# The blocks of queries placed by VectorE in eight halves instead of by ScalarE in four pieces

### What is the reference?

```python
def step(S, inp):
    k, v, q, beta = inp
    kn = k / (jnp.linalg.norm(k, axis=-1, keepdims=True) + 1e-06)
    retrieved = jnp.einsum('bhij,bhj->bhi', S, kn)
    delta = v - retrieved
    S = jnp.tanh(beta[..., None] * S + delta[..., None] * kn[..., None, :])
    Sq = jnp.einsum('bhij,bhj->bhi', S, q)
    out = Sq * jax.nn.silu(Sq)
    return (S, out)
S_final, outs = jax.lax.scan(step, S0, (k_all, v_all, q_all, beta_all))
...
x = x + 0.5 * _L0_ffn_ref(_layernorm(x, axis=-1), ...)
x = x + _L0_attn_ref(_layernorm(x, axis=-1), ...)
x = x + 0.5 * _L0_ffn_ref(_layernorm(x, axis=-1), ...)
```

### What does the change do?

`place_queries` goes from ScalarE to VectorE. A piece was one group g of all 64 steps in time and is now one group of 32, so there are eight instead of four. The first four (half 0) stand in slots 115, 119, 123 and 127 of the iteration that prepares the block, the other four (half 1) in slots 3, 7, 19 and 23 of the next; before, the four stood in slots 3, 7, 11 and 15 there. The counts that TensorE waits for follow.

```diff
--- before.py
+++ after.py
@@ -134,7 +134,7 @@
 INPUTS_DVE = (83, 84, 87, 91, 103, 107, 108, 111)
 INPUTS_PE = (92, 94, 98, 102)
 INPUTS_ACT = (93, 97, 101, 107, 111, 115, 119)
-QUERIES_PE, QUERIES_ACT = 112, (3, 7, 11, 15)
+QUERIES_PE, QUERIES_DVE = 112, ((-13, -9, -5, -1), (3, 7, 19, 23))
 PLACE_V = {2: ((1, 0), (1, 1))} | {STARTS[r] - 6 + 2 * b: ((r, b),) for r in range(2, NGRP) for b in range(B)}
 
 GD, GT, GA = 11, 3, 3
@@ -397,7 +397,7 @@
                     pe.wait_ge(ga, (p + 1) * GA)
                     if p == LAST_TILE_PASS:
                         pe.wait_ge(pa, TILES * PA)
-                        pe.wait_ge(queries_placed, TILES * G)
+                        pe.wait_ge(queries_placed, 2 * TILES * G)
                 if deep(p) == 2:
                     pe.wait_ge(gated, p * EC + e - 1)
                 elif e >= deep(p) or p > 0:
@@ -444,7 +444,7 @@
                 elif n == 3:
                     pe.wait_ge(pa, k * PA + 2)
                     if k >= 1:
-                        pe.wait_ge(queries_placed, G * k)
+                        pe.wait_ge(queries_placed, 2 * G * k)
                     pe.matmul(kq_ps[:, 0:M], XP[:], WK[:], start=True, stop=True).then_inc(pt, 1)
                 elif n == 4:
                     for h in range(2):
@@ -470,8 +470,8 @@
 
             def ask(j, b):
 
-                if b == 0:
-                    pe.wait_ge(queries_placed, G * (j + 1))
+                if b % PER_HALF == 0:
+                    pe.wait_ge(queries_placed, G * (2 * j + b // PER_HALF + 1))
                 if b % PER_HALF == 0 and j + b > 0:
                     pe.wait_ge(sq_taken, 4 * (2 * j + b // PER_HALF))
                 pe.wait_ge(turned_copied, 2 * (j * NBATCH + b + 1))
@@ -588,19 +588,6 @@
                 act.copy(ST[:, b % 2, 2 * half:2 * half + 2, :].rearrange("p i m -> p (i m)"),
                          turned_ps[:, 256 * half:256 * half + 256]).then_inc(turned_copied, 1)
 
-            def place_queries(j, g):
-
-                act.wait_ge(queries_up, j + 1)
-                if j >= 2:
-                    act.wait_ge(asked, (j - 1) * NBATCH)
-                else:
-                    act.wait_ge(query_blocks_cleared, 1)
-                    act.wait_ge(mask_built, 1)
-                b, rows = g // 2, slice(STEPS * (g // 2), STEPS * (g // 2) + STEPS)
-                act.activation(QBLK[rows, j % 2, :, g, :],
-                               kq_ps[rows, :].rearrange("p (s b t) -> p t s b", b=B, t=STEPS)[:, :, :, b], ACT.Identity,
-                               scale=MASK[rows, g % 2:g % 2 + 1]).then_inc(queries_placed, 1)
-
             def cell_inputs(k, n):
                 if n == 1:
                     act.wait_ge(pt, k * PT + 1)
@@ -680,9 +667,6 @@
                 for n in range(PA):
                     if there(k) and slot == INPUTS_ACT[n]:
                         cell_inputs(k, n + 1)
-                for g in range(G):
-                    if there(k - 1) and slot == QUERIES_ACT[g]:
-                        place_queries(k - 1, g)
 
             def iteration(k):
                 if k == 1:
@@ -912,6 +896,20 @@
                 dve.wait_ge(decayed_done[h], j * STEPS + t + 1)
                 dve.tensor_tensor(UU[:, h, :, :], QS[:, h, :, :], WT[:, h, :, :], ALU.subtract).then_inc(u_done, 1)
 
+            def place_queries(j, half, g):
+
+                dve.wait_ge(queries_up, j + 1)
+                if j >= 2:
+                    dve.wait_ge(asked, (j - 1) * NBATCH)
+                else:
+                    dve.wait_ge(query_blocks_cleared, 1)
+                    dve.wait_ge(mask_built, 1)
+                b, rows = g // 2, slice(STEPS * (g // 2), STEPS * (g // 2) + STEPS)
+                steps = slice(HALF * half, HALF * half + HALF)
+                dve.tensor_scalar(QBLK[rows, j % 2, steps, g, :],
+                                  kq_ps[rows, :].rearrange("p (s b t) -> p t s b", b=B, t=STEPS)[:, steps, :, b],
+                                  MASK[rows, g % 2:g % 2 + 1], None, ALU.mult).then_inc(queries_placed, 1)
+
             def cell_product(j, half):
                 steps = slice(HALF * half, HALF * half + HALF)
                 dve.wait_ge(osilu_done, 2 * j + half + 1)
@@ -932,6 +930,11 @@
                     cell_product(k - 1, 0)
                 if ffns(k + 1):
                     route_all(k + 1, route_slots(k)[0], slot)
+                for j in (k - 1, k):
+                    for half in range(2):
+                        for g in range(G):
+                            if there(j) and 2 * STEPS * k + slot == absolute(j, QUERIES_DVE[half][g]):
+                                place_queries(j, half, g)
                 for n in range(PD):
                     if there(k) and slot == INPUTS_DVE[n]:
                         cell_inputs(k, n + 1)
```

### What does the profiler show before the change?

One profiled execution on the slowest core, in us unless ns is written; L12 is line 12 of the kernel. 1 busy time (PEld: TensorE's weight loads), 2 busy tenths in 40 slices (PEclk: granted clock), 3 DMA queues, 4 the chain that ended last, 5 costly groups with the idle time before them and its releaser, 6 DMA issues.

```text
span 1595.5 us, 40618 instructions
## 1 busy us (share of the span) xinstructions
PE 1316.4 (83%) x8252; PEld 1143.1 (72%) x8252; DVE 1485.0 (93%) x14446; ACT 1400.0 (88%) x5827; POOL 50.6 (3%) x60
## 2 busy tenths in 40 slices
PE   6678888888888888888888888888888888888877
PEld 6568877776767767676777767777776767777776
DVE  4699999999999999999999999999999999998883
ACT  3698899999999999899999999999999989988782
POOL 0000000000000000000000000000000000000000
PEclk9797699999999999999999999999999999988797
DMA  6504013040401305040130504013050401304000
GB/s 134 115 3 109 6 37 80 5 114 5 103 12 33 85 5 114 5 104 11 34 84 5 114 5 108 8 36 83 5 114 5 103 12 30 87 3 114 3 3 2
DMA packets 43500, 81.28 MB, mean 51 GB/s; under 512 B 23856, under 2 KB 32880, under 8 KB 37104
## 3 DMA queue, kind: packets, MB, share of 16 engines
q1 hardware_dynamic: 43248, 78.67, 22.1%
HBM read 75.43 MB, written 3.21 MB: 49 GB/s over the span
## 4 chain that ended last, share of the span: by engine, by line
DVE 69%; issue 11%; ACT 11%; PE 8%; POOL 0%; DVEq 0%; POOLq 0%; ACTq 0%
DVE PR L894 24%; DVE UU L913 15%; DVE WT L907 10%; DVE HG L852 7%; DVE QS L902 7%; ACT QS L644 4%; DVE DEL L894 3%; ACT SR L651 3%; PE acc_ps L429 1%; PE up L408 1%; ACT HS L552 1%; PE up L409 1%; ACT ST L588 1%; ACT QBLK L600 1%; PE asked_ps L480 1%
## 5 line engine op out<-in xcount | busy, mean ns | idle before, releaser
L894 DVE CUSTOM_DVE_ANT_0 PR<-SR,KB 128x33 f32<-128x33 f32 x4096 | 616.6, 187 | 14.1 <-ACT SR L651 7.6
L651 ACT ACTIVATE SR<-UU 128x64 f32<-128x64 f32 x2048 | 523.7, 256 | 78.1 <-DVE UU L913 33.1
L644 ACT ACTIVATE QS<-SR,BN 128x32 f32<-128x32 f32 x2048 | 551.2, 318 | 23.6
L408 PE MATMUL up<-XT,WU 128*128 128x256 f32 (+1 forms) x1152 | 369.6, 404 | 182.9 <-DVE HG L852 179.4
L913 DVE TENSOR_TENSOR UU<-QS,WT 128x64 f32<-128x64 f32 x2048 | 447.9, 219 | 25.3 <-ACT QS L644 11.6
L907 DVE TENSOR_TENSOR WT<-KB,DEL 128x64 f32<-128x64 f32 x2048 | 444.3, 217 | 1.3
L408 PEld LDWEIGHTS up<-XT,WU 128*128 128x128 f32 x1152 | 184.1, 201 | 258.4 <-DVE HG L852 251.4
L429 PE MATMUL acc_ps<-WD,HG 128*128 128x128 f32 x2048 | 339.0, 282 | 9.7 <-DVE HG L852 8.3
L429 PEld LDWEIGHTS acc_ps<-WD,HG 128*128 128x128 f32 x2048 | 315.9, 196 | 37.4 <-DVE HG L852 16.6
L894 DVE DVE_READ_ACCUMULATOR2_ANT DEL<- 128x1 f32 x4096 | 332.5, 81 | 0.6 <-issue 0.5
L409 PE MATMUL up<-CT,SEL 128*128 128x256 f32 (+1 forms) x1152 | 320.8, 362 | 0.0
(11 more groups left out here) (100 smaller groups left out, 638.7 us busy)
## 6 DMA issues: line engine op xcount, KB each, us to landing
KB<-key_rows SPq DMA_DIRECT2D x192, 264.0 KB, 9.5
KB<-key_rows SPq DMA_DIRECT2D x64, 198.0 KB, 3.7
KB<-key_rows SPq DMA_DIRECT2D x64, 66.0 KB, 2.1
key_rows<-KT SPq DMA_DIRECT2D x32, 66.0 KB, 2.3
WU<-in_w_up SPq DMA_DIRECT2D x4, 512.0 KB, 6.9
WD<-in_w_down SPq DMA_DIRECT2D x4, 512.0 KB, 7.5
XX<-in_x SPq DMA_DIRECT2D x32, 32.0 KB, 2.1
out_y<-X1OUT SPq DMA_DIRECT2D x32, 32.0 KB, 1.9
```

What stands on the lines that cost most here:

```text
L408: pe.matmul(to[:, cols], WU[:, e, :, :], XT[p % 2][:, both, :], start=True, stop=True)
L644: ins = act.activation(QS[:, 1, :, hh], half_of(SR, (t - 1) % RING, 1).rearrange("p (j g) -> p g j", g=2)[:, hh, :], ACT.Identity, scale=B ...
L651: act.activation(half_of(SR, t % RING, h), UU[:, h, :, :].rearrange("p j g -> p (j g)"), ACT.Tanh).then_inc(s_done, 1)
L894: ins = dve.tensor_tensor_reduce(PR[:, g, :], rows_of(SR, (t - 1) % RING, h)[:, hh, :], rows_of(KB, t, h)[:, hh, :], 1.0, 0.0, ALU.mult, A ...
```

### How long did it take before?

| what | before |
|---|---|
| median time of 3 executions | 1595.68 us (1595.51 to 1597.96) |
| the profiled execution: its own time | 1597.24 us |
| its span | 1595.5 us |
| VectorE (DVE) busy | 1485.0 us, 93% |
| ScalarE (ACT) busy | 1400.0 us, 88% |
| TensorE (PE) busy | 1316.4 us, 83% |
| the chain that ended last, by engine | DVE 69%, issue 11%, ACT 11%, PE 8% |
| on that chain: the placement of queries, ACT line 600 | 1% |
| all placements: 64 instructions, 64 x 256 elements each | 464 ns in the median |

### Did it help?

The kernel now needs 0.95% more time.

The kernel after takes 1611.53 us in the median (1609.42 to 1614.76), against 1595.68 us before: a ratio of 1.0095, 95% interval 1.0083 to 1.0107. The change makes the kernel 15.9 us slower, 0.99 us for each of the 16 blocks.

What follows compares the result with a forecast made beforehand. The prediction took both VectorE (93% busy) and ScalarE (88%) as nearly full, each the limit in places. VectorE's 0.78 us less ScalarE's 0.55 gave 0.23 us a block, over 16 blocks 3.7 us more: 1599.5 us, range 1588 to 1609.

Steps and rivals of the forecast that it cites:

- VectorE, priced: Eight pieces between WT and UU: four late at 0.52 us together, four early at 0.26, 0.78 us a block more.
- the step that failed: Piece sized by the nearest tensor_scalar, 128 elements, 339 ns: estimated to hold VectorE 0.25 us, about 0.13 beyond UU's wait.
- its removal: Placements leaving ScalarE, 0.94 us a block on the chain: at most about 0.7 us gained, 0.55 counted.
- two early pieces cost nothing: Of the four early pieces, two fall into idle time of VectorE, 0.33 us before one UU; the other two cost 0.13 each.
- No new wait on the queries' matmuls: The queries' matmuls end near 790.7 us, before the first slot at 791.2, so VectorE gets no new wait there.
- The way named to a faster kernel: Piece holds VectorE only 0.18 us, 0.36 a block in all, ScalarE's relief 0.7: 5 us faster, 1590 us; chance of faster 0.36.
- The sum, 0.23 us a block: VectorE's added 0.78 us less ScalarE's relief of 0.55, over 16 blocks: 3.7 us more, 1599.5 us.
- the likeliest side: Chances given for the whole kernel: slower 0.42, faster 0.36, within 0.2% 0.22.

### Why was the prediction wrong?

The main cause of the measured 15.9 us is that half of the pieces start at partition 64. (WT is the outer product of a step of the recurrence, UU the difference behind it, the gate product HG an expert's product that stands between the two in every second step; a piece is one of the eight placements of a block, and stands between WT and UU in the other steps.) The placement copies queries onto the partitions of their batch row: groups 0 and 1 on partitions 0 to 63, groups 2 and 3 on 64 to 127, while all other work of VectorE starts at partition 0. In this kernel VectorE lives by overlap: a WT is 0.22 us long and the next instruction starts after 0.14. A piece on partitions 64 to 127 loses that overlap three times: it starts 0.25 us after WT instead of 0.14, UU starts 0.39 us after it instead of 0.26, and the next gate product 0.25 us after its WT instead of 0.14. With the pieces done over all 128 partitions from 0, in the same slots and with the same elements per partition, the kernel took 1598.72 us, 1.0014 of before, instead of 1611.53 us, 1.0095 of before: the holds are 12.8 of the 15.9 us. With groups 2 and 3 put into the slots of groups 0 and 1, and the other way round, the holds moved along with them, and the kernel took 1616.13 us. The Trainium skill states the rule ("VectorE: DVE Perf Modes", section "Two Vector instructions with no wait between them": an instruction whose input or output starts in another quadrant (32 partitions) than the last one in that memory waits until all before it have finished); the traces here agree with it in all three places, the PSUM read of a gate product a step later among them. Which operand of the piece brings on which hold (queries from PSUM, mask from SBUF, result to SBUF) was not tested one by one.

Point by point:

- VectorE, priced. The prediction gave each of eight pieces 0.25 us of VectorE, of which the wait of UU for WT hides 0.12, "about 0.13 us each". For groups 0 and 1 that holds: from WT to UU 0.40 us instead of 0.26, and steps 57, 59 and 1 grew by 0.10 to 0.15 us. For groups 2 and 3 it is the step that failed: it took a neighbour that starts at partition 0 as the model of all eight. They take 0.64 us from WT to UU, and 0.12 us more in the gate product behind: step 61 grew by 0.35 us and step 62 by 0.11, step 63 by 0.21 and step 0 by 0.12, step 9 by 0.33 and step 10 by 0.07. Against the kernel before with no placement at all, the eight pieces cost 1.47 us a block, where 0.78 was forecast: 0.92 is the hold, and 0.55 is what they cost with all of them started at partition 0. That 0.55 is also under the 0.78, in part because the late piece in step 63, priced at 0.13, cost nothing there: before the change VectorE stood idle for 0.09 us ahead of the next step's first PR (the retrieved value).
- The placement on ScalarE was on the chain for two of its four pieces a block, and its removal was counted as 0.55 us a block. That held nearly: steps 6, 7 and 8 became 0.51 us shorter, and the kernel before without any placement is 0.49 us a block shorter.
- That two early pieces cost nothing was right: step 3 grew by 0.02 us and step 11 by 0.06, though the piece of step 11 is a held one. It fell into the time that UU waits for ScalarE there, 0.33 us in the block looked at and 0.27 in the mean over the blocks. Behind step 3 VectorE had stood idle for 0.11 us, ahead of the first PR of step 4.
- No new wait on the queries' matmuls: right. VectorE waits for them once in the whole run, for 1.5 us, before the recurrence begins.
- The way named to a faster kernel rested on a piece that holds VectorE only 0.18 us and on a relief of 0.7 us a block. Neither came: a piece without the hold keeps VectorE for 0.26 us, and the relief is 0.49.
- The sum, 0.23 us a block, leaves out the hold. Without it, with all pieces started at partition 0, the block is 0.06 us longer than before, and the kernel took 1598.72 us, 1.5 us more than the kernel before measured beside it; the forecast was 3.7 us more, 1599.5 us. That these totals lie so close is in part luck, as both the price (0.78 against 0.55) and the relief (0.55 against 0.49) were put too high. With the hold the block is 0.98 us longer. Slower was named the likeliest side; the size, 3.7 us where 15.9 were measured, and the upper end of the range, 1609 us, were too small. No term of the sum asked on which partitions a piece starts.

### What carries over to other kernels?

When work is added to a VectorE whose instructions overlap, compare the start partition of every operand with that of its neighbours. Here a short instruction on partitions 64 to 127 between instructions that start at 0 cost 0.24 us more at the spot than the same one without the hold, and 0.12 us more at the next instruction that reads PSUM, unless VectorE had idle time there to take it. Running over all 128 partitions with a mask was within 0.02 us of the same length and free of it. And when work goes from one full engine to another, price what leaves by the steps in which that engine is the limit, and what comes by the distance between starts, not by either duration.

### What did the runs show of the hardware?

- The hold is kept for each memory by itself, as the cited rule has it: behind a piece that read PSUM from partition 64, the UU (SBUF only) is held at once, several SBUF-only instructions then run with full overlap (PR to PR 0.11 us, QS to WT 0.13), and the next reader of PSUM, a gate product 1.25 us after that UU, is held again (it starts 0.25 us after WT, 0.14 otherwise). This is read from the order of the instructions; no run changed the PSUM operand alone.
- A tensor_scalar of 128 elements from PSUM is 0.33 to 0.36 us long, on 64 partitions as on 128. From its start to that of the next instruction it takes 0.26 us in both cases, and 0.39 us when it starts at partition 64 and the next one at 0.
- A ScalarE that is busy 88% of the time, freed of 30 us of work (64 pieces of 0.46 us), gave back 8 us inside the blocks: of the four pieces of a block the two that stood on the chain, in steps 5 and 7, cost something. Behind the two in steps 1 and 3 the length of the steps did not change when all four were taken away (steps 2 to 5 within 0.01 us).
